# Keys and values of twelve heads as split products, with the copies, low parts and first transfers of an attention and MLP kernel rearranged

## What was changed

The second layer's heads 20 to 31 of the 32 (the four heads 16 to 19 of that layer stay as they were) get a separate transfer for their keys' and values' weights (`keys_values`) and one for query and output weights (`query_out`). ScalarE writes the high parts of key and value weights (`high`), VectorE the low parts (`low`), and `keys3` and `vals3` use three fp32r matmuls each in place of one float32 matmul; the context gets a high and a low part once. `fc_low` moves from GpSimd to VectorE, `fc_high` to the end of the first attention and the border before the head stage. At the start the load of `w0` is split, the constants are queued ahead of `xT`, and the copy of the first queries no longer waits for `kv_cols_done`. `batch_moments(0)` and the last `oT0_copy` change places with their neighbours.

```diff
EPS0, EPS1 = 1e-6, 1e-5
+SPLIT_FROM = H + SLOTS
 SCALE0, SCALE1 = HD ** -0.5, K ** -0.5
...
     return not (isinstance(n, int) and n <= 0)
+def kv_of(t):
+    return t[:, 0:W_MAT].rearrange("p (a c) -> p a c", a=2)[:, :, 0:D]
+def qo_of(t):
+    return t[:, 0:W_MAT].rearrange("p (a c) -> p a c", a=2)[:, :, D:]
...
+        wh, wl = (over(n, [P, SLOTS // 2, 2, 2, D], where) for n, where in (("wh", "xT"), ("wl", "mask")))
+        ctxTh, ctxTl = over("ctxTh", [P, DC, CK], "z0"), over("ctxTl", [P, DC, CK], "o0_0")
         hTm = [z[:].rearrange("p (c t) -> p c t", c=DC) for z in (z0, z1)]
...
         ident_in, bv_in, ln_in = (sem(n) for n in ("ident_in", "bv_in", "ln_in"))
-        ctx_in, w0_in, x_in, xt0_in, xt_in, mask_in, const_in, rows_in, mlp_in = (
-            sem(n) for n in ("ctx_in", "w0_in", "x_in", "xt0_in", "xt_in", "mask_in", "const_in", "rows_in", "mlp_in"))
+        ctx_in, w0_in, w0v_in, x_in, xt0_in, xt_in, mask_in, const_in, rows_in, mlp_in = (
+            sem(n) for n in ("ctx_in", "w0_in", "w0v_in", "x_in", "xt0_in", "xt_in", "mask_in", "const_in", "rows_in", "mlp_in"))
         out_done = sem("out_done")
...
         xb2_done = sem("xb2_done")
+        kv_in = [sem(f"kv_in{w}") for w in range(SLOTS)]
+        ctx_hi, ctx_lo, w_hi, w_lo = (sem(n) for n in ("ctx_hi", "ctx_lo", "w_hi", "w_lo"))
         fc_hi, fc_lo, hTm_hi, hTm_lo, g_hi, g_lo = (
...
             sp.dma_start(ctxT[:], ctxT_d).then_inc(ctx_in, 16)
-            sp.dma_start(w0[:], w0_d).then_inc(w0_in, 16)
+            sp.dma_start(w0[:, :, 0:D + KVH * HD], w0_d[:, :, 0:D + KVH * HD]).then_inc(w0_in, 16)
             sp.dma_start(ring[0][:], heads_d[0, :, 0:W_MAT]).then_inc(w_in[0], 16)
             sp.dma_start(mask[:], mask_d).then_inc(mask_in, 16)
+            sp.dma_start(w0[:, :, D + KVH * HD:], w0_d[:, :, D + KVH * HD:]).then_inc(w0v_in, 16)
             sp.dma_start(ident[:], ident_d).then_inc(ident_in, 16)
...
-            def head_round(r):
+            with sp.Fori(1, H // SLOTS + 1) as r:
                 for w in range(SLOTS):
...
-            with sp.Fori(1, H // SLOTS + 1) as r:
-                head_round(r)
             sp.wait_ge(hT_mm, HALF)
...
             sp.dma_start(fc2[:], fc2_d).then_inc(mlp_in, 16)
-            with sp.Fori(H // SLOTS + 1, ROUNDS) as r:
-                head_round(r)
+            def keys_values(h):
+                w = h % SLOTS
+                if h < SPLIT_FROM + SLOTS:
+                    sp.wait_ge(vT_mm, h - SLOTS + 1)
+                else:
+                    sp.wait_ge(w_lo, h - SLOTS - SPLIT_FROM + 1)
+                sp.dma_start(kv_of(ring[w]), kv_of(heads_d[h, :, 0:W_MAT])).then_inc(kv_in[w], 16)
+            def query_out(h):
+                w = h % SLOTS
+                sp.wait_ge(vw_mm, h - SLOTS + 1)
+                sp.wait_ge(bias_added, h - SLOTS + 1)
+                sp.dma_start(qo_of(ring[w]), qo_of(heads_d[h, :, 0:W_MAT])).then_inc(w_in[w], 16)
+            for h in range(SPLIT_FROM, SPLIT_FROM + 2):
+                keys_values(h)
+            for h in range(SPLIT_FROM, LAYERS * H):
+                query_out(h)
+                if h + 2 < LAYERS * H:
+                    keys_values(h + 2)
...
-            def fc_low(q):
-                pool.wait_ge(fc_hi, q + 1)
-                low, w, high = fc_quarter(q)
-                pool.tensor_tensor(low, w, high.bitcast(F32), ALU.subtract).then_inc(fc_lo, 1)
             def x_plus_bias(n, layer):
...
                 rstd_of(ln_of1(n), eps1[:])
-            for k in range(HP + 2, LAYERS * HP):
-                if k - HP - 2 < 4:
-                    fc_low(k - HP - 2)
-                head_columns(k, 2 * (k % 2))
+            with pool.Fori(SLOTS + 1, LAYERS * SLOTS) as r:
+                for k in range(2):
+                    head_columns(2 * r + k, 2 * k)
...
         def _(act):
-            act.dma_start(xT[:, :, 0:S], xT_d[:, :, 0:S]).then_inc(xt0_in, 16)
             act.dma_start(cols0[:], cols0_d).then_inc(const_in, 16)
             act.dma_start(blockmask[:], blockmask_d).then_inc(const_in, 16)
+            act.dma_start(xT[:, :, 0:S], xT_d[:, :, 0:S]).then_inc(xt0_in, 16)
             act.dma_start(hcols[:, 0:FIRST_COLS, :], heads_d[0:FIRST_COLS, :, W_BV:].rearrange("h p c -> p h c"))\
...
-            act.wait_ge(kv_cols_done, 2)
             act.wait_ge(bqs_done, 1)
...
                     .then_inc(q0_out, 1)
+            act.wait_ge(kv_cols_done, 2)
             kT_copies(0, 0, 2)
...
-            def pT_copies(n):
-                for g in range(2):
-                    act.wait_ge(pT_mm, 2 * n + g + 1)
-                    if g == 0 and some(n):
-                        act.wait_ge(o_mm, n)
-                    nc.scalar.copy(pT[:, 4 * g:4 * g + 4], pT_ps[g][:, :].rearrange("p (j t) -> p j t", j=4))\
-                        .then_inc(pT_out, 1)
+            def pT_copy(n, g):
+                act.wait_ge(pT_mm, 2 * n + g + 1)
+                if g == 0 and some(n):
+                    act.wait_ge(o_mm, n)
+                nc.scalar.copy(pT[:, 4 * g:4 * g + 4], pT_ps[g][:, :].rearrange("p (j t) -> p j t", j=4))\
+                    .then_inc(pT_out, 1)
...
                             nc.scalar.activation(px[:, HP:], px[:, HP:], ACT.Exp, scale=SCALE1).then_inc(exp_done, 1)
-                            if layer == 0:
-                                oT0_copy(TILES - 1, last_oT0_ps)
                         else:
...
                             hTm_copies(0)
-                        pT_copies(n + p)
+                        pT_copy(n + p, 0)
+                        if first and p == 0 and layer == 0:
+                            oT0_copy(TILES - 1, last_oT0_ps)
+                        pT_copy(n + p, 1)
                         if not last:
...
                             hT_copies(n + p + 2, p, layer + 1)
+                            for q in range(2 - p):
+                                fc_high(2 * p + q)
                         elif p == 0:
...
-            def pair1(k, at, w, last=False):
+            def pair1(k, at, w, last=False, high=None):
...
                     kT_copies(h + 2, after, 1)
+                if high:
+                    high(h + SLOTS, w)
                 ac_copy(h + 1, bass.ds(2 * at + 1, 1), w + 1, 1)
...
                     vT_copies(h + 2, after, 1)
+                if high:
+                    high(h + SLOTS + 1, w + 1)
                 bqk_copy(k, bass.ds(2 * at, 2), 1)
...
+            def high(h, w):
+                act.wait_ge(kv_in[w], 4 * (h - w) - 4 * SPLIT_FROM + 16)
+                act.wait_ge(vT_mm, h - SLOTS + 1)
+                nc.scalar.copy(wh[:, w // 2, w % 2], kv_of(ring[w])).then_inc(w_hi, 1)
             vT_copies(H, 0, 1)
             act.wait_ge(o_mm, TILES)
-            for k in range(HP, LAYERS * HP - 2):
-                pair1(k, k - HP, 2 * (k % 2))
-                if k - HP < 4:
-                    fc_high(k - HP)
+            nc.scalar.copy(ctxTh[:], ctxT[:]).then_inc(ctx_hi, 1)
+            fc_high(3)
+            with act.Fori(SLOTS, LAYERS * SLOTS - 1) as r:
+                for k in range(2):
+                    pair1(2 * r + k, 2 * r + k - HP, 2 * k, high=high)
             pair1(LAYERS * HP - 2, HP - 2, 0)
...
                 max0(i, p, 1)
-                if not next_tile:
-                    dve.wait_ge(x1_done, HALF)
-                    batch_moments(0)
                 out0(i - 1, 1 - p)
...
                     vw_even(h2, hp, w2)
+                    if last:
+                        dve.wait_ge(x1_done, HALF)
+                        batch_moments(0)
                 else:
...
-            def pair1(k, at, w):
+            def low(h, w):
+                dve.wait_ge(w_hi, h - SPLIT_FROM + 1)
+                nc.vector.tensor_tensor(wl[:, w // 2, w % 2], kv_of(ring[w]), wh[:, w // 2, w % 2].bitcast(F32),
+                                        ALU.subtract).then_inc(w_lo, 1)
+            def pair1(k, at, w, split=True):
...
                     vw_even(h + j, hp, w + j, 1)
+                    if split:
+                        low(h + SLOTS + j, w + j)
...
             dve.wait_ge(hcols2_in, 16)
-            for k in range(2):
-                pair1(HP + k, k, 2 * k)
-            for p in range(2):
+            dve.wait_ge(ctx_hi, 1)
+            nc.vector.tensor_tensor(ctxTl[:], ctxT[:], ctxTh[:].bitcast(F32), ALU.subtract).then_inc(ctx_lo, 1)
+            def fc_low(q):
+                dve.wait_ge(fc_hi, q + 1)
+                low, w, high = fc_quarter(q)
+                nc.vector.tensor_tensor(low, w, high.bitcast(F32), ALU.subtract).then_inc(fc_lo, 1)
+            def normal_ahead(p):
                 n = TILES + 2 + p
-                ln_moments(tile_of(2 + p), ln_of1(n))
                 dve.wait_ge(hT_mm, n - 1)
                 ln_normal(xn[p][:], tile_of(2 + p), ln_of1(n))
+            ln_moments(tile_of(2), ln_of1(TILES + 2))
+            pair1(HP, 0, 0)
+            normal_ahead(0)
```

(48 more changed lines are left out.)

## The computation

```python
B, Q, S1, S2 = (4, 32, 256, 256)      # x is 4 x 256 x 256, the context 4 x 64 x 256
D, H, K, F = (256, 16, 128, 1024)

def _cross_attention(q_in, kv_in, wq, bq, wk, bk, wv, bv, wo, bo, bias_k, bias_v):
    qh = (q_in @ wq + bq).reshape(b, q_len, H, K)
    kh = (kv_in @ wk + bk).reshape(b, t, H, K)
    vh = (kv_in @ wv + bv).reshape(b, t, H, K)
    kh = jnp.concatenate([kh, jnp.broadcast_to(bias_k, (b, 1, H, K))], axis=1)
    vh = jnp.concatenate([vh, jnp.broadcast_to(bias_v, (b, 1, H, K))], axis=1)
    weights = jax.nn.softmax(jnp.einsum('bqhk,bthk->bhqt', qh, kh) / jnp.sqrt(K), axis=-1)
    ctx = jnp.einsum('bhqt,bthk->bqhk', weights, vh).reshape(b, q_len, H * K)
    return ctx @ wo + bo

x = _L0_xattn_ref(x, ctx, mask, ...)                 # grouped attention, residual, layer norm
h = _layer_norm(x, ...);  x = x + _cross_attention(h, ctx, ctx, wq1, ...)
h = _layer_norm(x, ...);  x = x + _cross_attention(h, ctx, ctx, wq2, ...)
h = _layer_norm(x, ...);  x = x + gelu(h @ w_fc1 + b_fc1) @ w_fc2 + b_fc2
```

## The kernel as it stood

| what | value |
|---|---|
| median of three runs | 385.63 us (385.53 to 386.68) |
| the profiled execution's own time | 386.11 us |
| its span in the trace | 384.3 us |
| granted TensorE clock, mean | 0.996 of full |
| PE busy | 368.5 us (96%) |
| DVE busy | 265.4 us (69%) |
| ACT busy | 187.6 us (49%) |
| GpSimd busy | 90.7 us (24%) |

### Profiler output for the unedited kernel

How to read it: one execution, slowest core, us unless ns; L and a number is a source line. 1 busy time by engine, 2 the same in 40 slices (tenths; PEclk the granted TensorE clock), 3 DMA queues, 4 the chain that set the end, 5 groups by cost and what they waited for, 6 DMA issues and landing times.

```text
span 384.3 us, 6275 instructions
## 1 busy us (share of the span) xinstructions
PE 368.5 (96%) x2116; PEld 290.3 (76%) x2116; DVE 265.4 (69%) x426; ACT 187.6 (49%) x347; POOL 90.7 (24%) x158
## 2 busy tenths in 40 slices
PE   7799999999999989999999999999999999999997
PEld 6578888888887656666688878887666666789886
DVE  1585877877879797889872372326889899585451
ACT  2267666666667523422354765645422345545230
POOL 1040315315315205121110072100111124616000
PEclk9899999999999999999999999999999999999999
DMA  7942311311312031400001534420000000000001
GB/s 248 371 121 60 109 57 58 109 51 58 109 45 67 3 109 43 179 0 0 0 2 55 155 90 139 130 89 0 2 1 0 0 0 2 0 1 29 27 2 55
DMA packets 13062, 24.72 MB, mean 64 GB/s; under 512 B 5744, under 2 KB 7920, under 8 KB 12656
## 3 DMA queue, kind: packets, MB, share of 16 engines
q1 hardware_dynamic: 11952, 24.12, 19.6%
q10 hardware_dynamic: 1088, 0.31, 0.4%
HBM read 23.38 MB, written 1.05 MB: 64 GB/s over the span
## 4 chain that ended last, share of the span: by engine, by line
PE 83%; DVE 7%; DMA 3%; ACT 3%; issue 2%; POOL 1%; ACTq 0%; DVEq 0%; SPq 0%; POOLq 0%
PE bank L1213 32%; PE s_banks L1213 30%; PE bank L1281 3%; PE bank L1507 3%; DMA hcols<-in_heads_dram 2%; PE s_banks L1218 2%; PE bank L1219 2%; PE bank L1220 2%; PE bank L1218 2%; PE s_banks L1220 2%; PE s_banks L1219 2%; DVE mx L1050 1%; DMA ring<-in_heads_dram 1%; DVE sx L1046 1%; ACT pT L693 1%
## 5 line engine op out<-in xcount | busy, mean ns | idle before, releaser
L1213 PE MATMUL bank<-VW,pT 128*128 128x256 f32 (+1 forms) x256 | 59.7, 385 | 3.1 <-ACT pT L693 2.3
L1213 PE MATMUL s_banks<-ctxT,ring 128*128 128x256 f32 x240 | 59.2, 380 | 1.4 <-DMA ring<-in_heads_dram 1.4
L1213 PEld LDWEIGHTS bank<-VW,pT 128*128 128x128 f32 x256 | 47.3, 190 | 12.9 <-issue 4.6
L1213 PE MATMUL s_banks<-AC,hT 128*128 (+1 forms) x124 | 56.1, 593 | 0.3 <-issue 0.3
L1213 PEld LDWEIGHTS s_banks<-ctxT,ring 128*128 128x128 f32 x240 | 44.8, 190 | 8.3 <-DMA ring<-in_heads_dram 2.2
L933 DVE COPY VW<-bank 64x512 f32<-64x512 f32 (+1 forms) x32 | 21.8, 683 | 38.9 <-PE bank L1213 38.6
L693 ACT COPY pT<-bank 128x512 f32<-128x512 f32 x32 | 17.4, 589 | 60.8 <-PE bank L1507 60.8
L377 POOL TENSOR_TENSOR ve<-mv,eps 128x1 f32<-128x1 f32 x20 | 3.8, 190 | 165.9 <-DVE mv L816 165.9
L1213 PEld LDWEIGHTS s_banks<-AC,hT 128*128 128x128 f32 x124 | 23.2, 190 | 22.9 <-issue 22.2
L1213 PE MATMUL bank<-ring,vT 128*128 128x256 f32 x128 | 32.7, 380 | 0.0
L598 ACT COPY VW<-bank 64x512 f32<-64x512 f32 (+1 forms) x32 | 18.6, 581 | 24.3 <-PE bank L1213 24.2
(11 more groups left out here) (153 smaller groups left out, 748.0 us busy)
## 6 DMA issues: line engine op xcount, KB each, us to landing
ring<-in_heads_dram SPq DMA_DIRECT2D x32, 512.0 KB, 3.5
fc<-in_fc_dram SPq DMA_DIRECT2D x2, 1024.0 KB, 6.4
X<-in_x_tok_dram SPq DMA_DIRECT2D x1, 1024.0 KB, 10.6
out_dram<-X SPq DMA_DIRECT2D x8, 128.0 KB, 1.9
xT<-in_xT_dram SPq DMA_DIRECT2D x1, 768.0 KB, 12.0
w<-in_w_dram SPq DMA_DIRECT2D x1, 640.0 KB, 5.1
rows<-in_rows_dram SPq DMA_DIRECT2D x4, 128.0 KB, 10.0
ctxT<-in_ctxT_dram SPq DMA_DIRECT2D x1, 256.0 KB, 2.7
```

Of the source, the lines that this page charges most:

```text
L1213: return nc.tensor.matmul(out, lhsT, rhs, start=(k == 0), stop=(k == n - 1), **kw)
```

## Expected

TensorE was taken to bound the second layer's head stage. From 385.6 us, 3.7 (split products), 1.4 (gap) and 2.0 us (start) were subtracted, giving 378.5 us, range 376 to 381.5 us.

## Timing with the edit

Run time went down by 1.8%.

| | before | after |
|---|---|---|
| median, six runs each | 385.69 us (385.53 to 386.68) | 378.91 us (378.47 to 379.25) |
| ratio, 95% interval | 1 | 0.9816 (0.9804 to 0.9827) |
| span of the profiled execution | 384.3 us | 376.9 us |
| granted TensorE clock, mean | 0.996 | 0.999 |

The account below looks back on a forecast made before the run.

Parts of the forecast that it names:

- The split products: Head stage, second layer: 48 products at 0.355 instead of 0.432 us, all on TensorE's path, 3.7 us less.
- pair of about 6.9 us: Head stage: ScalarE's two more copies and VectorE's two subtractions per pair fit under a pair of about 6.9 us.
- The gap in the head stage: Near 226 us: TensorE's 1.4 us loss to late ring transfers goes once fc_low is on VectorE, 1.4 us less.
- The start: Kernel start: queries' copy no longer waits for kv_cols, first loads smaller; of 2.14 us idle TensorE, 2.0 us less.
- The borders: Moved moments and oT copy gain 0.2 us; early fc_high may delay an exp about as much; about 0 together.
- The way to the other side: First two pairs crowd VectorE, keys3 late in six split pairs: 1.5 us per pair, near 387.5 us; slower 0.04.

## Looking back

### Why the prediction was right, and where its reasons were not

The prediction was 378.5 us (376 to 381.5), the measured median 378.91 us. Its sum had three terms, and each named a loss that was there, but none had its size right: 3.7 us of split products measured 3.4, a gap of 1.4 us measured 1.9, and a start of 2.0 us measured about 1.5. The misses have opposite signs and nearly cancel, which is luck; and the reason behind the gap was only half of its cause.

**The split products, predicted 3.7 us: this is the main cause, 3.4 of the 6.8 us.** The step was that a float32 product of 256 columns costs TensorE 7.77/18 = 0.432 us, three fp32r products 0.355 us as in the MLP, and that 48 of them lie on the path. With plain float32 products put back into the new kernel and every copy and transfer left in it, the kernel took 382.3 us instead of 378.9, and the head stage 59.18 instead of 55.76 us, 3.4 us. That is 0.071 us for each of the 48 products instead of 0.077. A pair went from 7.77 to between 7.17 and 7.20 us; the forecast's pair of about 6.9 us didn't follow from its own price, which gives 7.77 - 8 x 0.077 = 7.15 us. It could be read off because TensorE was busy for all of the pair. ScalarE's and VectorE's copies were free, as forecast: the pair with plain products and all copies is again 7.77 us long, TensorE's own work.

**The gap in the head stage, predicted 1.4 us from moving the low parts off GpSimd.** The gap went, and it was worth 1.93 us: 61.11 us of stage before, 59.18 us with float32 products in the new kernel. The size came too small because only TensorE's idle time was counted. In the old kernel four groups of two float32 products started at 227.61, 229.56, 230.53 and 232.03 us and the next group at 232.99 us: 5.38 us, where eight products at 0.432 us take 3.45 us. The difference is the 1.93 us. These are rows of that gap:

```profile
222.89 2.37 DVE L821 TENSOR_SCALAR xn<-X,mv,rstd 128x256 f32<-128x256 f32 x1 [1.00 <-POOL rstd L379]
...
225.18 0.47 DVE L919 SCALAR_TENSOR_TENSOR bias_acc<-ring,hcols,bias_acc 128x256 f32<-128x256 f32 x1
...
229.56 1.13 PE L1213 MATMUL s_banks<-ctxT,ring 128*128 128x256 f32 x4 [0.92 <-DMA ring<-in_heads_dram]
...
232.03 1.13 PE L1213 MATMUL s_banks<-ctxT,ring 128*128 128x256 f32 x4 [0.47 <-DMA ring<-in_heads_dram]
```

The reason given was that a bias product took 1.97 us beside GpSimd's subtraction and so freed its ring slot late. That product (226.18 us, head 21) freed only the slot of the second and shorter wait. The first wait, 0.92 us, hung on head 20's bias product at 225.18 us, which took its usual 0.47 us but came late: ahead of it on VectorE stood both layer norms, the second with a scaling of 2.37 us, stretched by GpSimd, instead of 0.41. Three variants of the old kernel show what was needed for the gap:

- Low parts on VectorE, but ahead of head 20's bias product: the gap stayed (60.85 us of stage), though none of these instructions was stretched.
- Low parts on VectorE behind that product, layer norms in the old place: the gap went (59.18 us).
- Low parts still on GpSimd and layer norms taken around the first pair: the gap went too (59.19 us), though bias products of 0.48 us took up to 1.26 us.

What counts is when head 20's bias product is made. At 20.9 and 21.2 us into the stage the next ring transfer came too late, at 18.9 us it didn't. The keys of head 24, which need that slot, were due 24.2 us into the stage, and from the start of the bias product to theirs it took 4.1 to 4.4 us in the two late kernels, so the product was due about 20 us into the stage (an estimate). In the old kernel two things had to come together, the late place of the layer norms and the work on the low parts, be it on GpSimd beside what precedes that product or on VectorE ahead of it; taking either away is enough. The prediction named one of the two as the cause, and a change built on its words alone (low parts on VectorE at the old place) gained at most 0.2%.

In the new kernel the move off GpSimd has become needed for another reason. With the low parts back on GpSimd the new kernel took 382.9 us, 4.0 us more, because VectorE's low part of the head weights takes 2.24 us instead of 0.69 beside GpSimd's subtraction and the first split product waits for it (columns: us in all, times, longest):

```profile
PE s_banks L1288 <- DVE wl L1204: 3.1, 3, 1.3
```

The Trainium skill, on its page "SBUF — State Buffer", section "Who interferes with whom", says that a VectorE instruction with two inputs in SBUF contends with a GpSimd instruction that reads SBUF, that one in a two-port mode contends with GpSimd too, and that whichever issues first keeps the shared ports while the other blocks. These runs agree: the subtraction with two SBUF inputs went from 0.69 to 2.24 us and ended 0.55 us behind the GpSimd instruction beside it, the layer norm's scaling went from 0.41 to 2.38 us and ended 0.15 us behind its own, and the copy out of PSUM between them kept its 0.68 us.

**The start, predicted 2.0 us from 2.14 us of idle TensorE.** The step was that the copy of the first queries waited for the key columns and that the first loads were smaller. The idle time fell to 0.56 us. With nothing but the wait moved, the old kernel gained 2.0 us by the ratio (interval 1.3 to 2.6 us); with nothing but the transfers reordered, 1.3 us (0.8 to 1.8 us). Together in the new kernel they reach the same landmark as the wait alone: the keys of heads 2 and 3 start at 29.42 us with both, 29.33 us with the wait moved, 29.64 us with the queues reordered. So the two parts are two ways of paying the same wait. Three profiled executions with the old start have that landmark at 30.75, 30.86 and 31.08 us, which makes the usual gain about 1.5 us, and the term of 2.0 us too large. The 2.2 us between the two profiles, and part of the 2.0 us by the ratio, hold a drop of TensorE's clock in some executions of the old kernel, told below: against its executions at the full clock alone (median 385.5 us) the moved wait gained 1.6 us and the reordered transfers 0.8 us (median 384.7 us of their nine). That drop is why the profiles differ by 7.4 us and the medians by 6.8.

**The borders, predicted about nothing.** The net is about nothing, but not term by term. The copy of the last `oT0`, put behind the first copy of `pT`, took away a wait of TensorE of 1.04 us and put the kernel 1.3 us further ahead; a wait of 0.66 us for VectorE's `pxm` one tile later took most of that back, so that 0.4 us stayed. 0.5 us was lost again around the early high parts of the MLP's weights. Both are read from landmarks of the two traces; neither change was run alone, so what made them is argued and not shown.

**The way to the other side, a crowded VectorE that starves the split products.** It didn't happen: TensorE was busy for 7.17 of 7.17 us in the pair in which VectorE worked 6.87 us, and in the whole head stage it never waited for a low part.

### What to carry to other kernels

Where the profile shows TensorE busy for a whole repeating stage, a cheaper form of its products is worth its price times their number, and two rows of the trace are enough to price it. Helpers on the other engines were free here even in a pair in which VectorE worked 96% of the time, but not where GpSimd worked on SBUF beside them. A long instruction next to a gap is a suspect, not yet the cause: find the transfer that each wait ends on, then the instruction that released it, count back to when that one had to be done, and look at everything that stands ahead of it on its engine, before moving one thing. Price a gap from start to start of the work around it, and not by the idle time alone. When two changes shorten the same wait, test them apart and count the wait once.

### What the runs showed of the hardware

TensorE's clock fell in the profiled execution of the kernel before, about a microsecond after its 2.14 us of idle time at the start had ended at 12.78 us. Busy time and granted clock of two stretches of it:

```profile
14.00:16.50 2.50, 2.50 (x7) 2.03 (x8) 2.38 (x2) 0.00 (x0) 0.00 (x0) 0.54 1.03 383
16.50:20.00 3.50, 3.50 (x15) 2.90 (x15) 3.43 (x4) 2.49 (x5) 0.00 (x0) 0.84 1.12 291
```

The same stretch with nearly the same idle time, 2.07 us, in the old kernel with only the order of its layer norms changed:

```profile
14.00:16.50 2.50, 2.50 (x14) 2.22 (x13) 2.29 (x2) 0.53 (x2) 0.00 (x0) 1.00 1.02 382
```

With the clock at 0.54 of full, near the lower of its two levels (1.2 of 2.4 GHz), 7 matmuls are recorded in 2.5 us instead of 14, and the keys of heads 2 and 3 started at 31.64 us, 0.6 to 0.9 us later. Three profiled executions with the old start and 1.8 to 2.1 us of idle time kept 1.00. So whether this start costs that much more differs between executions of the same code.

The mean clock of each execution bears this out. The drop above takes about 1.7 us of full clock out of 384 us, which is a mean of 0.996 (an estimate from the two rows). Of 34 executions of the kernel before whose mean clock was recorded, 21 have 0.996 and took 386.1 to 386.9 us; of the 13 at 0.999 or 1.000, twelve took 385.3 to 386.0 us and one 386.4. The medians of the two groups, 386.4 and 385.5 us, lie 0.9 us apart. Of the 19 executions of the three variants with the old start, 8 have 0.994 or 0.996. With the transfers reordered it is 1 of 10, and with the wait moved, the new kernel and its two variants included, 0 of 18. That the drop lies at the start in all of them is likely; only the profiled execution shows its place.
